# A four-part graph network: relation one-hots made half a tile's window at a time, and other lags in the second gcn pass

## The edit

- In the relation passes a tile's window is cut into two parts, and one VectorE instruction makes all one-hots of a part (up to 14 chunks). They go to a ring of three parts that lies in `stream`, free in these passes. TensorE signals after the first part and after the tile, in place of every pair, and the drain after each tile is gone.
- In gcn2, TensorE does the product of tile t-2 ahead of the turn of tile t-1 (before: turn and product of t-1). VectorE does the rows of t-1 and then product and statistics of t-3 (before: product of t-2, rows of t-1). ScalarE applies the norm (Relu with scale and bias) and writes the table of hop1; VectorE makes only reciprocal and shift.

```diff
-    PAIRS = [(window(t)[1] - window(t)[0]) // 2 for t in range(TILES)]
+    def hot_parts(t):
+        lo, hi = window(t)
+        cuts = [lo, lo + (hi - lo + 2) // 4 * 2, hi]
+        return list(zip(cuts, cuts[1:]))
+
+    HOT_WIDE = max(b - a for t in range(TILES) for a, b in hot_parts(t))
+    HOT_RING = 3
...
+        rel_hot = stream[:].rearrange("p k d -> p (k d)")[:, 0:HOT_RING * HOT_WIDE * P].rearrange(
+            "p (k c d) -> p k c d", c=HOT_WIDE, d=P)
...
-                     "gcn2": [(1, lambda t, b: turn("gcn2", halves[0:1], t)),
-                              (1, lambda t, b: rows_product("gcn2", t, [w2_sb[:]]))],
+                     "gcn2": [(2, lambda t, b: rows_product("gcn2", t, [w2_sb[:]])),
+                              (1, lambda t, b: turn("gcn2", halves[0:1], t))],
...
                     pe.wait_ge(agg_free, before * TILES + t + 1)
-                    for c in range(lo, hi):
-                        quad, pair = c // QUAD, before * sum(PAIRS) + sum(PAIRS[:t]) + (c - lo) // 2
-                        if c == lo or c % QUAD == 0:
-                            pe.wait_ge(s_scat[quad % GQ], (quad // GQ + before * ROUNDS + 1) * (16 * QUAD))
-                        if c % 2 == 0:
-                            pe.wait_ge(onehot_ready, pair + 1)
-                        slot = c % GRING
-                        mm = pe.matmul(agg[t % 2][:, 0:D], onehot[:, pair % QUAD * 2 + c % 2, :],
-                                       gathered[:, slot * D:(slot + 1) * D], start=c == lo, stop=c == hi - 1)
-                        if c % 2:
+                    for k, (first, end) in enumerate(hot_parts(t)):
+                        hot = 2 * (before * TILES + t) + k
+                        pe.wait_ge(onehot_ready, hot + 1)
+                        for c in range(first, end):
+                            quad, slot = c // QUAD, c % GRING
+                            if c == lo or c % QUAD == 0:
+                                pe.wait_ge(s_scat[quad % GQ], (quad // GQ + before * ROUNDS + 1) * (16 * QUAD))
+                            mm = pe.matmul(agg[t % 2][:, 0:D], rel_hot[:, hot % HOT_RING, c - first, :],
+                                           gathered[:, slot * D:(slot + 1) * D], start=c == lo, stop=c == hi - 1)
+                            if c % QUAD == 0 and c > lo and last_tile(quad - 1) == t:
+                                mm.then_inc(quad_free, 1)
+                        if k == 0:
                             mm.then_inc(pair_free, 1)
-                        elif c % QUAD == 0 and c > lo and last_tile(quad - 1) == t:
-                            mm.then_inc(quad_free, 1)
-                    pe.drain().then_inc(agg_ready, 1)
+                        else:
+                            mm.then_inc(agg_ready, 1)
...
+            def gcn2_table(t, b):
+                n = "gcn2"
+                root(n, t)
+                act.wait_ge(s_rstd, 2 * (len(NORMED) + t + 1))
+                nc.scalar.activation(ht(t), xt(t), ACT.Relu, scale=small[:, 0, 3:4], bias=small[:, 0, 4:5]
+                                     ).then_inc(s_scaled, 1)
+                act.wait_ge(s_scaled, TILES + t + 1)
+                nc.scalar.activation(table("hop1", t), ht(t), ACT.Copy, scale=dinv[:, t, 1:2]
+                                     ).then_inc(S[n, "table_ready"], 1)
+
             parts = {
-                "gcn2": [(2, lambda t, b: root("gcn2", t)), (1, lambda t, b: copy_turned("gcn2", 1, t))],
+                "gcn2": [(3, gcn2_table), (1, lambda t, b: copy_turned("gcn2", 1, t))],
...
                 norm_stats(n, step, xt(t))
-                norm_rows(n, step, t, xt(t), ht(t))
-                step(nc.vector.tensor_scalar(table("hop1", t), ht(t), d(t, 1), None, ALU.mult))
-                dve.sem_inc(S[n, "table_ready"], 1)
+                dve.wait_ge(S[n, "std_ready"], t + 1)
+                if t:
+                    dve.wait_ge(S[n, "table_ready"], t)
+                nc.vector.reciprocal(small[:, 0, 3:4], small[:, 0, 2:3]).then_inc(s_rstd, 1)
+                dve.wait_ge(s_rstd, 2 * (len(NORMED) + t) + 1)
+                nc.vector.scalar_tensor_tensor(small[:, 0, 4:5], small[:, 0, 0:1], -1.0, small[:, 0, 3:4],
+                                               ALU.mult, ALU.mult).then_inc(s_rstd, 1)
...
-            static_tiles(None, [(2, gcn2_product), (1, gcn2_rows)],
-                         [(1, gcn2_rows), (2, gcn2_product), (1, gcn2_product)])
+            static_tiles(None, [(1, gcn2_rows), (3, gcn2_product)])
...
-                    for c in range(lo, hi, 2):
-                        pair = before * sum(PAIRS) + sum(PAIRS[:t]) + (c - lo) // 2
-                        dve.wait_ge(pair_free, pair + 1)
-                        at = pair % QUAD * 2
-                        nc.vector.scalar_tensor_tensor(onehot[:, at:at + 2, :],
-                                                       iota[:].unsqueeze(1).broadcast_to([P, 2, P]),
+                    for k, (first, end) in enumerate(hot_parts(t)):
+                        hot = 2 * (before * TILES + t) + k
+                        if hot >= HOT_RING:
+                            used = (hot - HOT_RING) // 2 + 1
+                            if k:
+                                dve.wait_ge(pair_free, QUAD + used)
+                            else:
+                                dve.wait_ge(agg_ready, used)
+                        nc.vector.scalar_tensor_tensor(rel_hot[:, hot % HOT_RING, 0:end - first, :],
+                                                       iota[:].unsqueeze(1).broadcast_to([P, end - first, P]),
                                                        tilebase[:, t:t + 1],
-                                                       edges[:, c:c + 2, 1:2].broadcast_to([P, 2, P]), ALU.add, ALU.is_equal
-                                                       ).then_inc(onehot_ready, 1)
+                                                       edges[:, first:end, 1:2].broadcast_to([P, end - first, P]),
+                                                       ALU.add, ALU.is_equal).then_inc(onehot_ready, 1)
```

## What the kernel has to compute

```python
edge_index = jnp.stack([src, dst])            # 53,125 edges sorted by dst, 3,125 nodes, 256 features
x = x + sage(relu(layernorm(x)), ...)         # weighted neighbour sums
h = jnp.maximum(_layernorm(x, axis=-1), 0.0)
x = x + gcn2(gcn1(h))                         # the gcn part:
    # gcn_conv: h = x @ W; out = segment_sum(h[s] * (dinv[s] * dinv[d])[:, None], d) + b   (twice, relu between)
h = jnp.maximum(_layernorm(x, axis=-1), 0.0)
x = x + hops(h)                               # two hops with edge weights, then h @ W.T + b
h = jnp.maximum(_layernorm(x, axis=-1), 0.0)
x = x + rel2(rel1(h))                         # the relation part:
    # _rgcn_layer: xt = einsum('ni,rio->rno', x, W)              (8 relations)
    #              msg = relu(xt[edge_type, src] + b)
    #              out = segment_sum(msg, dst)
```

## Where the time went without the edit

| | |
|---|---|
| median of 3 runs | 2945.73 us (2941.1 to 2945.91) |
| the profiled execution | 2947.24 us, span 2945.3 us |
| granted TensorE clock over the span | 0.933 |
| busy: TensorE / weight loads / VectorE | 2555.3 (87%) / 1936.7 (66%) / 1346.8 us (46%) |
| busy: ScalarE / GpSimd | 556.5 (19%) / 830.3 us (28%) |
| gathers of rel1, first to last issue done (1840.0 to 2371.5 us) | 416, GpSimd busy 404.8, VectorE 200.9, TensorE 452.8 us |
| gathers of rel2 (2402.0 to 2934.0 us) | 416, GpSimd busy 405.4, VectorE 151.5, TensorE 364.9 us |
| first gcn2 matmul / first hop1 matmul | 931.2 / 1085.8 us |

### One profiled run, no edit

The page is one execution under the profiler, slowest core; times in us unless marked ns, Lnnn a source line. Parts: engine busy times, 40 slices in busy tenths (PEclk is TensorE's granted clock), DMA queues, the critical chain, the costliest instruction groups (busy, mean ns, idle before and its releaser), DMA issues.

```text
span 2945.3 us, 34009 instructions
## 1 busy us (share of the span) xinstructions
PE 2555.3 (87%) x12757; PEld 1936.7 (66%) x12758; DVE 1346.8 (46%) x3042; ACT 556.5 (19%) x1692; POOL 830.3 (28%) x867
## 2 busy tenths in 40 slices
PE   6599999999889889999999999588898966677776
PEld 4488888888755458888777775355665545455554
DVE  7778888877456651111333334233434332223322
ACT  1155555555400000000111112011111110000000
POOL 2000000000000000000000000777777747777776
PEclk9799999999989999999999999899999998877877
DMA  2022222222256334444444443455454533333333
GB/s 74 1 101 101 85 101 100 86 100 86 84 188 214 134 123 154 149 155 145 133 146 138 136 141 112 134 156 151 145 160 147 153 125 108 107 111 108 110 108 98
DMA packets 144215, 361.52 MB, mean 123 GB/s; under 512 B 21408, under 2 KB 85006, under 8 KB 144042
## 3 DMA queue, kind: packets, MB, share of 16 engines
q1 hardware_dynamic: 45940, 194.06, 18.9%
q0 software_dynamic: 39936, 109.11, 13.1%
q10 hardware_dynamic: 58166, 56.07, 5.5%
HBM read 242.08 MB, written 117.07 MB: 122 GB/s over the span
## 4 chain that ended last, share of the span: by engine, by line
PE 48%; POOL 26%; DVE 12%; issue 11%; ACT 2%; DMA 1%; DVEq 0%; PEld 0%; PEldq 0%; SPq 0%; POOLq 0%; ACTq 0%
POOL gathered L660 26%; PE agg L934 22%; PE y L754 7%; PE agg L834 6%; PE y L795 4%; PE prod L747 3%; DVE gathered L1450 1%; ACT gathered L1118 1%; PE agg L823 1%; PE y L798 1%; PE turn_ps L732 1%; PE agg L1013 1%; DVE y_sb L1417 1%; DVE slot_hot L1427 1%; DVE t_sb L1479 1%
## 5 line engine op out<-in xcount | busy, mean ns | idle before, releaser
L660 POOL DMA_INDIRECT gathered<-table_rel,idx_rel x832 | 811.0, 975 | 2092.5 <-DMA table_rel<-t_sb 1839.7
L1013 PE MATMUL agg<-gathered,onehot 128*128 128x256 f32 x2400 | 652.4, 432 | 241.2 <-DMA gathered<-table_rel,idx_rel 211.6
L1013 PEld LDWEIGHTS agg<-gathered,onehot 128*128 128x128 f32 x2400 | 505.7, 216 | 393.2 <-DMA gathered<-table_rel,idx_rel 249.7
L1760 DVE SCALAR_TENSOR_TENSOR onehot<-iota,tilebase,edges 128x256 f32<-128x256 f32 x600 | 286.8, 486 | 718.0 <-PE agg L1013 696.9
L934 PE MATMUL agg<-t_sb,stream 128*128 128x256 f32 (+1 forms) x1875 | 380.7, 365 | 8.1 <-DMA stream<-counts_dense 8.1
L934 PE MATMUL agg<-gathered,stream 128*128 128x256 f32 (+1 forms) x1875 | 379.4, 361 | 0.0
L934 PEld LDWEIGHTS agg<-t_sb,stream 128*128 128x128 f32 (+1 forms) x1875 | 301.3, 161 | 83.3 <-issue 10.9
L934 PEld LDWEIGHTS agg<-gathered,stream 128*128 128x128 f32 (+1 forms) x1875 | 298.7, 159 | 73.0
L834 PE MATMUL agg<-h_sb,stream 128*128 128x257 f32 x1250 | 336.2, 393 | 0.0
L1059 ACT COPY turned<-turn_ps 128x256 f32<-128x256 f32 (+2 forms) x100 | 40.3, 403 | 1219.9 <-PE turn_ps L732 1219.9
L795 PE MATMUL y<-gathered,relw 128*128 128x128 f32 x1300 | 238.0, 291 | 24.5 <-ACT t_sb L1135 17.9
(11 more groups left out here) (186 smaller groups left out, 1973.6 us busy)
## 6 DMA issues: line engine op xcount, KB each, us to landing
table_rel<-y_sb ACTq DMA_DIRECT2D x176, 256.0 KB, 3.2
stream<-weights_dense SPq DMA_DIRECT2D x50, 832.0 KB, 4.4
stream<-counts_dense SPq DMA_DIRECT2D x50, 800.0 KB, 4.3
stream<-weights_dense SPq DMA_DIRECT2D x50, 768.0 KB, 4.3
weights_dense<-stream SPq DMA_DIRECT2D x25, 832.0 KB, 3.4
weights_dense<-stream SPq DMA_DIRECT2D x25, 768.0 KB, 3.2
gathered<-table_rel,idx_rel POOLq DMA_INDIRECT x832, 2.8
counts_dense<-t_sb SPq DMA_DIRECT2D x25, 416.0 KB, 4.0
```

What stands on the lines that cost most here:

```text
L660: pool.indirect_dma_start(gathered[:, slot * D:(slot + 1) * D], None, tables[n], bass.IndirectOffsetOnAxis(ap=idx_rel[:, c:c + 1], axis=0) ...
L1013: mm = pe.matmul(agg[t % 2][:, 0:D], onehot[:, pair % QUAD * 2 + c % 2, :], gathered[:, slot * D:(slot + 1) * D], start=c == lo, stop=c == ...
L1760: nc.vector.scalar_tensor_tensor(onehot[:, at:at + 2, :], iota[:].unsqueeze(1).broadcast_to([P, 2, P]), tilebase[:, t:t + 1], edges[:, c:c ...
```

## Timing with the edit

The kernel now needs 1.6% more time.

The changed kernel takes 2992.66 us (median of 8 runs, 2986.82 to 2995.64) against 2945.76 us before: a ratio of 1.0159, 95% interval 1.0148 to 1.017, so 47 us slower. The profiled execution took 2994.26 us with a span of 2992.2 us.

A forecast was written before the change was run, and what follows sets the result against it. The prediction took GpSimd gathers to bound both relation passes, with TensorE waiting for gathered rows. From 2946 us, -23 us in gcn2 and +72 us of gather stalls gave 2995 us, range 2955 to 3020.

The forecast's parts named there:

- Gathers bind both relation passes, so VectorE's saved time buys nothing, and neither do the removed drains: Relation passes: 416 GpSimd gathers each, about 1.25 us apart, set the time; halved one-hot work and removed drains save nothing.
- A gather that starts inside a one-hot waits for its rest, less some 0.12 us: Relation passes: two SBUF inputs lock the shared port; short one-hots already cost 29 ns per gather, 24 us in all.
- A one-hot of 12 chunks lasts about 1.8 us: Relation passes: 128 more columns cost VectorE 0.13 us, so a one-hot of 1536 columns takes about 1.8 us.
- Nearly every one-hot stalls one gather, by about 1.0 us, +72 us in all: Relation passes: 100 long one-hots outlast the 1.25 us between gathers and cost some 96 us in place of 24.
- gcn2 gains 23 us, as TensorE's waits of 0.95 us a tile vanish: Second gcn pass: longer lags remove the waits for VectorE and ScalarE, about 0.95 us per tile; 24 tiles give -23 us.
- The end of gcn2 stays as it is, within 1 us: End of the second gcn pass: claimed unchanged, within 1 us.

## Afterwards

### Why the prediction was right, and where a term was off

The prediction gave 2995 us; measured were 2992.66. The main cause of the outcome is this: each long one-hot reads two inputs from SBUF and so holds up, until it ends, a gather that starts on GpSimd meanwhile. The 98 long one-hots that ran beside gathers held up one each. That adds 100.8 us to the gathers' busy time, over what 832 gathers of the median 946 ns would take, where 600 short ones added 23.9 us, on the engine that bounds both relation passes. With the long one-hots kept and one input moved to PSUM, the kernel took 2893.8 us instead of 2992.7, and the mean gather fell from 1067 to 946 ns.

- **Gathers bind both relation passes, so VectorE's saved time buys nothing, and neither do the removed drains.** Right. VectorE's one-hot time fell from 287 to 181 us. With one input read from PSUM in both forms, the gathers of rel1 took 519.9 us from first to last with long one-hots and with short ones, and those of rel2 519.8 and 519.7 us.
- **A gather that starts inside a one-hot waits for its rest, less some 0.12 us.** Right. A gather 0.81 us into a one-hot of 2.08 us took 1.15 us longer, one 0.11 us into 1.82 us took 1.58 us longer. The Trainium skill, "SBUF — State Buffer", section "Who interferes with whom", says that a VectorE instruction with two SBUF inputs contends with a GpSimd instruction that reads SBUF; the gathers take their row numbers from a tile there. By that rule the conflict must go when one input leaves SBUF, and the trace agrees: with an input in PSUM no gather took over 0.97 us but rel1's first (1152 ns, and with no one-hot beside it), though the one-hots still lasted 1815 ns.
- **A one-hot of 12 chunks lasts about 1.8 us.** Right: the median was 1819 ns. The estimate took the slope from adds of 128 and 256 columns and the base from the short one-hot.
- **Nearly every one-hot stalls one gather, by about 1.0 us, +72 us in all.** Right, a little low: 98 gathers were held up by 1.03 us on the mean, and what one-hots add to the gathers grew by 76.9 us. With the short one-hots put back and the gcn2 half kept, the kernel took 2915.7 us, so the long ones cost 77.0 us. What makes the cost grow though the busy time falls is the length against the gathers' period of 1.25 us: only 165 of the 600 one-hots of 0.48 us held a gather up, by 0.15 us on the mean, while one of 1.8 us can't fall between two gather starts. And the wait that it causes grows with its length too.
- **gcn2 gains 23 us, as TensorE's waits of 0.95 us a tile vanish.** This term was mis-sized. The waits did vanish from the tiles' steady run, but the first gather of rel1 started 28.9 us earlier, and the gcn2 half alone gained about 31 us (2915.7 against 2946.75). Two sizes in it were off. The waits before were 0.51 and 0.35 us in the usual tile, 0.86 us, and not 0.95: the tile that the prediction read, with 0.88 us before its turn, stands alone, and the waits of all tiles before the last come to 19.7 us. And the prediction counted only idle time. From the start of the sum's last matmul to the next tile's first there were 2.05 us before (1042.73 to 1044.78) and 0.70 us after (1045.21 to 1045.91), a saving of 1.35 us where 0.86 us were idle. The other 0.49 us are mostly the tails of the matmuls ahead of the waits: idle time counts from the end of the matmul ahead, 0.33 us after its start, but a matmul that needn't wait starts 0.11 to 0.16 us after the one ahead.
- **The end of gcn2 stays as it is, within 1 us.** Slightly off: from the last tile's sum to the first matmul of hop1 there were 6.0 us before (1079.79 to 1085.82) and 7.3 us after (1049.97 to 1057.27), 1.3 us more. The pass as a whole, from its first matmul to hop1's first, shrank by 29.9 us, from 154.6 to 124.8 us.
- That the total came within 3 us is in part luck: 6 us too little gain ahead of the gathers and 5 us too little loss cancel in the sum.

### What to carry to other kernels

Where GpSimd gathers bind a stage, look for VectorE instructions with both inputs in SBUF beside them, and compare their length with the gathers' period before you merge short ones into long ones: fewer instructions and less busy time can cost the bounding engine more. Move one input to PSUM (one copy of 128 columns here, worth 99 us in the changed kernel and 25 us in the old one), or cut the long instruction into several back to back (worth 73 us). Where a wait on TensorE goes away, count the tail of the matmul ahead of it as well as the idle time, and read the waits of several tiles before you take one for the rule.

### What the runs showed of the hardware

- The hold lasts per instruction, even in a dense sequence: with each part made by instructions of at most 0.81 us back to back, the longest gather took 1.48 us, against 2.78 us with one instruction for the part.
- The wait the other way is tiny. The Trainium skill, "SBUF — State Buffer", section "SBUF: two separate sides", says that whichever instruction starts first gets the port pair for its whole length and that the other blocks. Gathers that start inside a one-hot, past about its first 0.09 us, agree with it. One-hots that start inside a gather don't: in the kernel before, 409 of the 600 short ones did so, and none of these took over 0.49 us where the median is 0.485. Here the measurement decides.
- When a gather first needs the port can be estimated from the gathers that were held up: they end 0.82 us after the one-hot does, so they need it about 0.13 us after their start (0.95 - 0.82).
- About the first 0.09 us of a one-hot are an exception. In the kernel before, 30 gathers started there and took their usual 0.95 us; the one-hot was the longer one, by up to 0.07 us (551 ns at most). In the changed kernel 8 gathers did the same.
- Gathers that wait show it as a longer own duration, not as idle time: the idle time in front of them stays "issue", 250.4 us before and 250.7 us after. So the conflict stands in none of the waits here. The gap between the median (946 ns) and the mean (1067 ns) of the line shows it.
